# Autocorrelation stage: crossed spectra written by ScalarE from the plain transform's banks

**Profile.** The page is one execution under the profiler, slowest core; times in us unless marked ns, Lnnn a source line. Parts: engine busy times, 40 slices in busy tenths (PEclk is TensorE's granted clock), DMA queues, the critical chain, the costliest instruction groups (busy, mean ns, idle before and its releaser), DMA issues. The chain is left out here.

```text
span 5255.8 us, 61343 instructions
## 1 busy us (share of the span) xinstructions
PE 4771.7 (91%) x21074; PEld 2751.1 (52%) x21074; DVE 2434.1 (46%) x5625; ACT 1925.3 (37%) x3619; POOL 106.3 (2%) x142
## 2 busy tenths in 40 slices
PE   8999999978887879998949999999999998999798
PEld 5555555645555544444635655656565553444344
DVE  3333333334444422221596648484764833777322
ACT  2222222236666610000475546363544612343000
POOL 0000000000000000000000000000000000000111
PEclk9999999889898989999979999999999999999999
DMA  2000000011111031112314444544444442111221
GB/s 106 24 24 24 24 24 24 16 52 50 41 49 42 33 111 48 40 48 112 148 69 171 146 169 146 187 149 162 161 152 165 143 164 93 69 68 64 105 74 66
DMA packets 104101, 467.82 MB, mean 89 GB/s; under 512 B 10834, under 2 KB 12755, under 8 KB 87507
## 3 DMA queue, kind: packets, MB, share of 16 engines
q1 hardware_dynamic: 103890, 465.00, 24.8%
HBM read 414.63 MB, written 50.33 MB: 88 GB/s over the span
## 5 line engine op out<-in xcount | busy, mean ns | idle before, releaser
L1750 PE MATMUL g_ps<-g_ring,g_xT 128*128 128x344 f32 x2048 | 600.8, 453 | 66.3 <-DVE g_s L1562 66.3
L1766 PE MATMUL g_ps<-g_ring,g_sT 128*128 128x512 f32 (+1 forms) x1408 | 610.0, 593 | 0.6
L1710 PE MATMUL g_ps<-g_ring,g_xT 128*128 128x344 f32 x2048 | 598.6, 455 | 8.5 <-DMA g_ring<-in_w_gate 7.8
L1750 PEld LDWEIGHTS g_ps<-g_ring,g_xT 128*128 128x128 f32 x2048 | 387.4, 190 | 264.6 <-issue 68.7
L1710 PEld LDWEIGHTS g_ps<-g_ring,g_xT 128*128 128x128 f32 x2048 | 390.8, 191 | 217.1 <-issue 15.9
L1628 ACT ACTIVATE g_spare_act<-g_high,g_small 128x1504 bf16<-128x1504 uint16 x256 | 394.2, 1540 | 205.6 <-DVE g_small L1528 122.9
L1766 PEld LDWEIGHTS g_ps<-g_ring,g_sT 128*128 128x128 f32 (+1 forms) x1408 | 265.6, 190 | 332.2 <-issue 330.6
L1628 ACT ACTIVATE g_spare_act<-g_low,g_small 128x1504 bf16<-128x1504 uint16 x256 | 394.3, 1541 | 118.9 <-DVE g_small L1528 105.5
L547 ACT ACTIVATE a_probs<-a_ps,a_nmax 128x128 f32<-128x128 f32 x512 | 180.9, 365 | 603.1 <-DVE a_nmax L459 601.9
L1501 DVE TENSOR_SCALAR_CACHE_REDUCE g_spare<-g_low,g_small 128x1248 uint16<-128x1248 uint16 x256 | 377.0, 1510 | 18.1 <-issue 5.6
L588 PE MATMUL a_ps<-a_wqkv,a_xT 128*128 128x512 f32 x768 | 369.1, 627 | 17.1 <-ACTq L522 12.2
(11 more groups left out here) (228 smaller groups left out, 6113.3 us busy)
## 6 DMA issues: line engine op xcount, KB each, us to landing
g_ring<-in_w_gate SPq DMA_DIRECT2D x64, 1376.0 KB, 6.3
g_ring<-in_w_up SPq DMA_DIRECT2D x64, 1376.0 KB, 5.9
g_ring<-in_w_down SPq DMA_DIRECT2D x80, 1024.0 KB, 5.0
a_xn<-in_x SPq DMA_DIRECT2D x16, 512.0 KB, 4.6
a_xt<-in_x SPq DMA_DIRECT2D x16, 512.0 KB, 4.6
x<-a_xt SPq DMA_DIRECT2D x16, 512.0 KB, 2.6
w_xn<-x SPq DMA_DIRECT2D x16, 512.0 KB, 4.1
w_cpad<-in_ctx SPq DMA_DIRECT2D x16, 512.0 KB, 3.6
```

What stands on the lines that cost most here:

```text
L1710: last = nc.tensor.matmul(PS[:, 4 + n % 4, 0:WIDE], xT[:, 2 * half + p, c, :], ring[:, b % RING, c * WIDE:(c + 1) * WIDE], start=(c == 0), ...
L1750: last = nc.tensor.matmul(PS[:, 4 + n % 4, 0:WIDE], xT[:, 2 * half + p, c, :], ring[:, b % RING, c * WIDE:(c + 1) * WIDE], start=(c == 0), ...
L1766: last = nc.tensor.matmul(PS[:, 2 * p + h, :], sT[0:q, p, c, :], ring[0:q, g % RING, col:col + BANK], start=(c == 0), stop=(c == len(IC) - 1))
```

**Timings so far.**

| what | value |
|---|---|
| time, median of 3 | 5257.74 us (5241.1 to 5263.06) |
| the profiled execution, its own time | 5257.58 us |
| its span in the profile | 5255.8 us |
| TensorE busy (matmul) | 4771.7 us, 91% |
| VectorE busy | 2434.1 us, 46% |
| ScalarE busy | 1925.3 us, 37% |
| first and last matmul of the stage | 4401.5 and 4888.1 us |
| mean granted TensorE clock | 0.96 |

**Reference program.**

```python
def _autocorrelation(Q, K, V):          # H = 8 heads, d = 128, L = 128
    qf = jnp.fft.fft(q, axis=2)
    kf = jnp.fft.fft(k, axis=2)
    corr = jnp.fft.ifft(qf * jnp.conj(kf), axis=2).real
    topk = int(C * np.log(L))           # 9
    w, idx = jax.lax.top_k(corr.transpose(0, 1, 3, 2), topk)
    w = jax.nn.softmax(w, axis=-1)
    out = jnp.zeros_like(v)
    for i in range(topk):
        g = jnp.minimum(idx[:, :, None, :, i] + pos, L - 1)
        out = out + w[:, :, None, :, i] * jnp.take_along_axis(v, g, axis=2)
x = x + _autocorrelation(_layernorm(x), ctx, ctx)
```

**Modification.** Only the plain transform of K and the two plain ones of V (even, odd) are made. For each bank ScalarE makes three copies instead of one: the whole bank into the plain tile, and each half of the partitions into the other half of the crossed tile. TensorE's v3 no longer stands between wT and w0. The matrices for the crossed transforms are dropped, so the table that is loaded has 11 matrices in place of 14.

```diff
-KF, KS, VE, VES, VO, VOS, WE, WO, INV, INVS, INV_E, INV_ES, INV_O, INV_OS = range(14)
-MATRICES = 14
+KF, VE, VO, WE, WO, INV, INVS, INV_E, INV_ES, INV_O, INV_OS = range(11)
+MATRICES = 11
+C_HALF = P // 2
...
-        ahead = ["k0", "k1", "q"]
-        rest = ["v0", "v1", "v2", "wT", "v3", "w0", "w1"]
+        ahead = ["k", "q"]
+        rest = ["v0", "v1", "wT", "w0", "w1"]
...
+                def both_orders(where, plain, crossed):
+                    for j, (bank, turn) in enumerate(where):
+                        t = slice(j * BANK, (j + 1) * BANK)
+                        act.wait_ge(full[bank], turn)
+                        nc.scalar.activation(plain[:, t], PS[:, bank, :], ACT.Copy)
+                        nc.scalar.activation(crossed[C_HALF:P, t], PS[0:C_HALF, bank, :], ACT.Copy)
+                        nc.scalar.activation(crossed[0:C_HALF, t], PS[C_HALF:P, bank, :], ACT.Copy).then_inc(free[bank], 1)
...
-                    for i in range(2):
-                        evacuate(at(f"k{i}", it, p, last), kf[:, i, :])
+                    both_orders(at("k", it, p, last), kf[:, 0, :], kf[:, 1, :])
                     act.drain().then_inc(kf_ready, 1)
...
-                    for i in range(3):
-                        evacuate(at(f"v{i}", it, p, last), vf[:, i, :])
+                    for i in range(2):
+                        both_orders(at(f"v{i}", it, p, last), vf[:, 2 * i, :], vf[:, 2 * i + 1, :])
+                    act.drain().then_inc(vf_ready, 1)
                     if not is_first(b):
                         act.wait_ge(wT_read, b)
                     evacuate(at("wT", it, p, last), wT[:, :])
                     act.drain().then_inc(wT_ready, 1)
-                    evacuate(at("v3", it, p, last), vf[:, 3, :])
-                    act.drain().then_inc(vf_ready, 1)
...
-                    for i in range(2):
-                        transform(at(f"k{i}", it, p, last), [KF + i], [kv[:, slot, :]])
+                    transform(at("k", it, p, last), [KF], [kv[:, slot, :]])
...
-                    for i in range(3):
+                    for i in range(2):
                         transform(at(f"v{i}", it, p, last), [VE + i], [kv[:, p, :]])
+                    pe.drain().then_inc(kv_tile[p].free, 16)
                     pe.wait_ge(w_ready, b + 1)
...
-                    transform(at("v3", it, p, last), [VE + 3], [kv[:, p, :]])
-                    pe.drain().then_inc(kv_tile[p].free, 16)
-                    pe.nop().then_inc(w_read, 1)
+                    pe.drain().then_inc(w_read, 1)
```

More of the change, by code:

```diff
@@ L2329, in forward @@
         re, im = spectrum(size, freqs, pad)
-        plain, swapped = np.concatenate([re, im], 1), np.concatenate([im, re], 1)
+        plain = np.concatenate([re, im], 1)
         if ends:
             plain[:, half] = spectrum(size, [size // 2], pad)[0][:, 0]
-        return plain, swapped
+        return plain
     def inverse(size, freqs, ends, sign):
@@ L2346, in dft_matrices @@
     g = np.arange(half)
-    mats = [*forward(P, g, True, False), *forward(2 * P, 2 * g, True, True), *forward(2 * P, 2 * g + 1, False, True),
-            forward(2 * P, 2 * g, True, False)[0], forward(2 * P, 2 * g + 1, False, False)[0],
+    mats = [forward(P, g, True, False), forward(2 * P, 2 * g, True, True), forward(2 * P, 2 * g + 1, False, True),
+            forward(2 * P, 2 * g, True, False), forward(2 * P, 2 * g + 1, False, False),
             *inverse(P, g, True, -1.0), *inverse(2 * P, 2 * g, True, 1.0), *inverse(2 * P, 2 * g + 1, False, 1.0)]
```

**Effect.** The kernel now needs 0.56% more time.

| | time, median | runs | ratio to before | 95% interval |
|---|---|---|---|---|
| before | 5247.55 us (5241.1 to 5263.06) | 6 | | |
| after | 5278.13 us (5270.52 to 5285.09) | 6 | 1.0056 | 1.0041 to 1.0071 |

The changed kernel is slower by 31 us. Three more runs of the kernel before were added beside those of the first table; they moved its median from 5257.74 to 5247.55 us. The profiled execution of the changed kernel took 5283.5 us, with a span of 5281.7 us.

What follows compares the result with a forecast made beforehand. The prediction took TensorE to bound the kernel before and ScalarE's queue in front of wT after the change. 5257.7 - 23 (shorter batches) + 12 (clock falls) gave about 5246 us, range 5224 to 5268.

Steps and rivals of the forecast that it cites:

- The removed transforms are worth about 5.1 us a batch: On TensorE: dropping three transforms, twelve instructions a batch, frees about 5.1 us, 82 us over 16 batches, not all expected.
- The new limit: Before the w transforms: ScalarE's queue in front of wT limits, so a batch gets 1.5 us shorter, not 5.1.
- The v copies start every 0.49 us: ScalarE's twelve v copies: pitch 0.49 us, 1.46 us a bank, w starting near 4580.8 against 4582.36; about 23 us in all.
- After the longer gap the clock may fall: In the w transforms: half-speed clock costs 1 to 1.9 us in half of the batches, 12 us in all.
- VectorE binds nothing: Before the w transforms: VectorE's weights are ready at 4575.4, so they hold nothing up.
- the strongest way to the other side: Clock falls every batch, crossed copies take 0.6 us: a batch 1.6 us longer, 5285 us; slower by over 0.5% given 0.05.
- the forecast gap: On TensorE between wT's transposes and w, with v3 gone: about 3.9 us idle while wT waits.

**Why the prediction was wrong, and where it was right.**

**What caused the result.** The change takes three of the transforms of every batch off TensorE, about 5.1 us, and puts the work in ScalarE's queue, as twelve copies in front of the one that TensorE waits for, wT. TensorE then stands idle for 4.8 us a batch, which gives nearly all of the 5.1 us back. In the later part of each such wait or at its end its granted clock falls to 0.50 for several microseconds, so that from the start of the w transforms to the start of corr 6.1 us pass where it was 4.05. Over the batches of the stage this last part is the loss: when most of the idle time was filled with useless matmuls and nothing else was changed, the kernel took 5251.8 us, level with the kernel before (5249.54 us beside it), against 5278.13 us for the change as it was made. And when ScalarE copied wT between the copies of v0 and v1, with the same amount of work, the wait fell to 1.0 us, the clock stayed at 1.00 in the middle of the stage, and the kernel took 5200.0 us.

Point by point:

- *The removed transforms are worth about 5.1 us a batch of TensorE's time, and won't come out as a gain of that size.* Right. K's transform alone, with V left as it was, shortened a batch by 1.6 us where 1.7 was reckoned for it, and the time to 5229.0 us. With wT copied between v0 and v1 the whole change shortened it by 3.3 us.
- *The new limit is ScalarE's queue in front of wT.* Right. TensorE's wait of 67.5 us in 14 batches stands at exactly that place, and had not been there before.
- *The v copies start every 0.49 us, so w starts 1.5 us earlier and a batch gains that, 23 us in all.* Wrong, and the first step that failed. The 0.49 us came from whole copies that follow each other, and the three copies of a bank, two of them crossed halves, start about 0.61 us apart: the twelve took 7.29 us, where 5.8 was reckoned. From the first v matmul to the first w matmul 9.9 us passed (4579.16 to 4589.06), where 8.5 was reckoned. The difference of 1.4 us is nearly the whole gain that was forecast. From the start of corr to the start of w a batch took 25.5 us after the change and 29.67 - 4.05 = 25.6 us before it. With the copies left in their own partitions, K's whole ones started 0.49 us apart, V's halves 0.60 us where the first partition changed and 0.49 us where it didn't.
- *After the longer gap the clock may fall, in half of the batches, at 1 to 1.9 us each, 12 us in all.* The mechanism was right, the term too small. The gap was 4.8 us, not 3.9, mainly since the copies took longer; the clock fell in every batch, and w took 6.10 - 4.05 = 2.05 us longer on average, about 29 us over the 14 batches that wait.
- *VectorE binds nothing.* Right for this kernel: its weights were ready at 4582.3, while ScalarE was at the v copies. Once wT was copied earlier it did bind a little, 15.7 us of TensorE's waits.

The forecast sum was 5257.7 - 23 + 12. With both terms at their measured size it is 5257.7 + 0 + 29 = 5287 us, and 5277 us from the median of before with all its runs, 5247.55. The case named as the strongest way to the other side, both the slower pitch and a fall of the clock in every batch, at 5285 us, is what happened, to within 7 us. It had been given as unlikely (0.05 for slower by over 0.5%), although half of it stood in the trace of before: a wait of 3.26 us there had already taken the granted clock to 0.50, and the forecast gap was longer than that.

**What to carry to other kernels.**

When work moves from the engine that bounds a stage to another one, look at what stands behind it in the other engine's queue: the same copies made the kernel 31 us slower with all twelve of V's in front of the copy that TensorE waited for, and 48 us faster with half of V's behind it. Work that fills a wait can also hold TensorE's clock up, as the matmuls put into the 4.8 us wait did (1.00 in place of 0.86 to 0.97). So price a removed filler by the idle time that it leaves and by the matmuls after it, which here ran at a mean clock of 0.54 to 0.71. And take an instruction's pitch only from a row of the same shape and partitions as the new one.

**What the runs showed of the hardware.**

- Copies of 512 fp32 columns by ScalarE lasted 0.58 to 0.64 us whether they covered 64 or 128 partitions. They started 0.47 to 0.50 us after their predecessor when both began at the same partition, and 0.58 to 0.62 us after it when the first partition of input or output changed from 0 to 64 or back. A bank read twice by whole copies cost nothing extra.
- Extra matmuls made a kernel faster: 3.69 us of them in every batch took 26 us off the time, by the clock (w to corr 4.05 us in place of 6.10, the rest of a batch 25.4 in place of 25.5).
- The price of a fallen clock varied although the waits were alike: after waits of 4.6 to 4.9 us, the w transforms took from 5.54 to 7.01 us to the start of corr. It came round every four batches (7.01, 6.29, 5.61, 5.54, then 6.94, 6.22, 5.61, 5.58). The windows of 1 us show that the stretch at 0.50 differed in place and length: about 4556 to 4562.8 in the batch of 7.01 us, 4586.7 to 4593.6 in that of 6.29, which spent over 2 us of it in the wait, and 4651.6 to 4655 in that of 5.54. What sets this was not tested.
